# A graph layer's edge stage: half of TensorE's products moved ahead of two transposes, and a loop body of eight groups

**Trace summary.** How to read it: one execution, slowest core, us unless ns; L and a number is a source line. 1 busy time by engine, 2 the same in 40 slices (tenths; PEclk the granted TensorE clock), 3 DMA queues, 4 the chain that set the end, 5 groups by cost and what they waited for, 6 DMA issues and landing times. The chain is left out here.

```text
span 6987.4 us, 145368 instructions
## 1 busy us (share of the span) xinstructions
PE 5239.1 (75%) x25669; PEld 4157.0 (59%) x25671; DVE 4996.9 (72%) x16299; ACT 3796.2 (54%) x11067; POOL 3912.8 (56%) x4602
## 2 busy tenths in 40 slices
PE   7466666666666666799989777777878777866499
PEld 5345454555455452599965566666666666654398
DVE  5677777777777777433346788898888888978622
ACT  4344444444444444433321688888888888864133
POOL 4576666666666664100011677777777777754122
PEclk9677777777777776799999899999999999987699
DMA  5444444444444445311135788888888888865211
GB/s 147 111 127 117 115 116 115 117 120 113 118 116 120 117 115 180 110 54 54 54 107 186 262 288 287 288 287 288 286 288 286 289 286 289 287 217 188 76 54 47
DMA packets 625037, 1191.88 MB, mean 171 GB/s; under 512 B 109668, under 2 KB 336856, under 8 KB 624438
## 3 DMA queue, kind: packets, MB, share of 16 engines
q0 software_dynamic: 235392, 727.07, 34.1%
q1 hardware_dynamic: 283524, 310.13, 14.5%
q10 hardware_dynamic: 105778, 151.69, 6.8%
HBM read 1051.00 MB, written 137.48 MB: 170 GB/s over the span
## 5 line engine op out<-in xcount | busy, mean ns | idle before, releaser
L710 POOL DMA_INDIRECT e_R<-hq_d,e_idx x1664 | 1626.9, 978 | 788.5 <-issue 488.9
L1790 POOL DMA_INDIRECT h_R<-qv_d,h_idx x1856 | 1757.3, 947 | 555.1 <-issue 524.8
L1841 PE MATMUL h_pA<-h_R,h_OH 128*128 128x256 f32 x3712 | 1025.2, 438 | 491.5 <-ACT h_OH L1890 394.6
L797 PE MATMUL e_pA<-e_R,e_W 128*128 x3712 | 1313.6, 530 | 33.2 <-issue 18.9
L1841 PEld LDWEIGHTS h_pA<-h_R,h_OH 128*128 128x128 f32 x3712 | 800.7, 221 | 714.8 <-ACT h_OH L1890 396.4
L797 PEld LDWEIGHTS e_pA<-e_R,e_W 128*128 128x128 f32 x3712 | 1005.6, 278 | 268.1 <-issue 51.8
L1826 PE MATMUL h_pK<-h_kt,h_OHT 128*128 128x256 f32 x3712 | 849.6, 381 | 21.7 <-DMA h_kt<-k_d 13.3
L1826 PEld LDWEIGHTS h_pK<-h_kt,h_OHT 128*128 128x128 f32 x3712 | 704.3, 191 | 129.5 <-DVE h_prod L1918 20.4
L1890 ACT ACTIVATE h_OH<-h_OH,h_ssum,h_minus 128x128 f32<-128x128 f32 x1856 | 739.5, 480 | 7.8
L1918 DVE TENSOR_TENSOR h_prod<-h_pK,h_R 128x1024 f32<-128x1024 f32 x464 | 561.9, 1220 | 237.5 <-DMA h_R<-qv_d,h_idx 220.4
L827 ACT ACTIVATE e_W<-e_OH,e_w 128x128 f32<-128x128 bf16 x1856 | 567.3, 388 | 7.5
(11 more groups left out here) (343 smaller groups left out, 8994.5 us busy)
## 6 DMA issues: line engine op xcount, KB each, us to landing
h_kt<-k_d SPq DMA_DIRECT2D x928, 128.0 KB
e_drow<-drow_d ACTq DMA_DIRECT2D x232, 256.0 KB
h_drow<-drow_d SPq DMA_DIRECT2D x232, 256.0 KB, 5.8
h_R<-qv_d,h_idx POOLq DMA_INDIRECT x1856, 5.0
e_R<-hq_d,e_idx POOLq DMA_INDIRECT x1664
x_d<-f_x SPq DMA_DIRECT2D x98, 256.0 KB, 3.1
gxrow<-x_d SPq DMA_DIRECT2D x98, 256.0 KB, 2.6
qv_d<-p_qvk ACTq DMA_DIRECT2D x98, 256.0 KB, 2.1
```

The costliest lines, as they stand in the source:

```text
L710: g.indirect_dma_start(R[:, r, j, :], None, s.hq_d[:, :], bass.IndirectOffsetOnAxis(ap=idx[:, cycle, r, j:j + 1], axis=0)).then_inc(m_g[k] ...
L797: last = pe.matmul(pA[:, u % 2, half, n % 2, :], W[:, u % 2, n * CH + j, :], R[:, ds(slots[n], 1), j, 0:D], start=j == 0, stop=j == CH - 1)
L1790: g.indirect_dma_start(R[:, r, n // CH, n % CH, :], None, s.qv_d[:, :], bass.IndirectOffsetOnAxis(ap=idx[:, k, r, n:n + 1], axis=0)).then_ ...
L1841: last = pe.matmul(pA[:, n // 2, n % 2, :], OH[:, u % 2, n * CH + j, :], R[:, u % DEEP, n, j, D:], start=j == 0, stop=j == CH - 1)
```

**Old kernel.**

- time, median of 3 runs: 6988.35 us (6983.66 to 6991.24)
- the profiled execution: 6989.18 us; its span is 6987.4 us
- PE busy: 5239.1 us (75%)
- DVE busy: 4996.9 us (72%)
- ACT busy: 3796.2 us (54%)
- POOL busy: 3912.8 us (56%)
- 1000 to 2500 us, inside the stage: PE 983.50, DVE 1126.34, ACT 714.72, POOL 1005.37 us busy; granted PE clock 0.75

**Computes.**

```python
def _L0_gnn_ref(x, Wv, bv, wq, bq, wk, bk, src, dst):
    h = x @ Wv + bv
    q = h @ wq + bq
    k = h @ wk + bk
    e = q[src] + k[dst]
    c = jnp.where(e > 0, e, 0.2 * e)
    m = jax.ops.segment_max(c, dst, num_segments=n)
    ex = jnp.exp(c - m[dst])
    s = jax.ops.segment_sum(ex, dst, num_segments=n)
    attn = ex / s[dst]
    msg = h[src] * attn[:, None]
    return jax.ops.segment_sum(msg, dst, num_segments=n)
```

**Patch.**

`RING` goes from 4 to 8, so that the loops of PE, ACT and DVE over the groups of this stage have bodies of eight groups. In PE's step the first half of the products of group b moves in front of the transposes of the maxima of group b + 1; the second half stays behind them. VectorE's and ScalarE's order within a step is as it was.

```diff
-RING = 4
+RING = 8
 ...
                     totals(i, u)
+                    sums(i, u, 0, slots)
                     if left != 0:
                         turn_maxima(*after(i, u, RING))
-                    sums(i, u, 0, slots)
                     sums(i, u, 1, slots)
```

**After the run.** Run time went up by 2.3%.

The changed kernel takes 7145.39 us (median; 7142.73 to 7150.04), the kernel before 6987.86 us in the same comparison: 157.5 us more, a ratio of 1.0226 with a 95% interval of 1.0209 to 1.0244. The prediction was 7330 us, between 7200 and 7440 us: the direction came true, the size was less than half of what was forecast.

What follows compares the result with a forecast made beforehand. The prediction took VectorE to bound the first edge stage: 6988 us, plus 447 us for later maxima, minus 104 us for fewer loop turns, gives 7331 us. It forecast 7330 us, between 7200 and 7440 us.

Steps and rivals of the forecast that it cites:

- VectorE bounds the stage, and PE's wait for the maxima was slack: First edge stage: VectorE sets the pace, PE waits for it; removing PE's wait for the maxima gains nothing.
- Eight products take 3.4 us, so that the transposes start 3.9 us after the totals' start: Ordinary group on PE: eight products ahead take 3.4 us, delaying the transposes from 1538.48 to about 1540.7 us.
- rows for 2.7 and for 3.9 us: Alternative times for the eight products: 2.7 us gives about 7190 us in all, 3.9 us about 7430 us.
- way to the other side: PE at full clock from the first product: 0.3 us lost a group, 6945 us; faster by over 0.2% had 0.06.
- L937 follows the transposes by 1.14 us, now as before: VectorE's L937 keeps its 1.14 us distance behind the transposes, so it starts at 1541.8 us, 2.2 us later.
- 447 us forecast: Loss from VectorE's later maxima in the first edge stage: 203 of 232 groups at 2.2 us each.
- 29 loop turns fewer give back 104 us: Loops of eight groups make 29 turns in place of 58; at 3.6 us of VectorE each, 104 us come back.
- The turn hides the products in one group of eight: At a loop turn the products fit under VectorE's 3 us of idling, so only 203 of 232 groups pay.

**Why the direction was right and the size was not.**

The main cause of the measured 157.5 us: VectorE sets the pace of this stage, and the changed order lets it wait for products that it does not need. Its wait in front of the shifts (L937), for the transposed maxima, rose from 280.6 to 568.9 us over the launch; its waits at loop turns (L920) fell from 210.1 to 88.5 us. The sum of the two, +167 us, is the outcome but for about 13 us of the span's 153.5. With the longer loops alone, PE's order as before, the kernel took 6865.6 us; with the new order alone, in loops of four, 7215.1 us.

**VectorE bounds the stage, and PE's wait for the maxima was slack: right.** That wait went from 322.7 us to 20.2 us in the window from 1000 to 2500 us, and PE's wait for the splits grew from 156.0 to 404.5 us. The kernel became slower although an engine lost its largest wait. With a quarter of the products ahead of the transposes the time was 6857.9 us, with none 6865.6, with half 7145.4, with three quarters 7441.5, all in loops of eight: nothing is lost as long as what stands ahead fits into the time in which VectorE makes its maxima and waits for them anyway, and beyond that a further quarter costs 287 and then 296 us.

**Eight products take 3.4 us, so that the transposes start 3.9 us after the totals' start: right, with luck in the exact size.** In the 141 groups between 600 and 2400 us that are not at a loop turn, that distance has a median of 3.99 us and a mean of 3.89 us: 0.42 us to the first product and 3.47 us from there to the transposes. The prediction's own terms, 0.35 us of totals and 3.4 us, make 3.75 us, and its 1540.7 us for the transposes holds 0.14 us more. It had rows for 2.7 and for 3.9 us, and none for the 3.4 us between them that it took. Its way to the other side, a full clock from the first product on, did not happen: the eight products come after PE's idle stretch, at a granted clock of 0.50 in the group shown, with the following eight at 0.93, and in none of the 141 groups was their mean clock above 0.70. The Trainium skill ("TensorE: Matmul & The Clock Gate", Part 1: The HAM clock gate) says that the array's clock is halved when it has idled and released by sustained work. The shares of 0.50 and 0.93 agree with it.

**L937 follows the transposes by 1.14 us, now as before: wrong, and this is the step that failed.** Before, L937 came 2.81 us after the totals' start: 1.67 us to the transposes and 1.14 us more. The prediction put 3.9 us in place of the 1.67 and kept the 1.14, so 2.2 us were lost in each of 203 groups, the 232 less the 29 at loop turns. But 1.14 us was the distance in a group in which PE stood waiting for the maxima. In the 141 groups where products ran right up to the transposes, the mean is 0.48 us, while at loop turns, where PE waits again, it is still 1.22 us. The 0.66 us between, in 203 groups, are 134 us of the 447 us forecast. It is the size of one term, not the mechanism.

With the measured values the sum closes. With the longer loops alone L937 comes 2.87 us after the totals' start, the mean of 160 groups that are not at a turn, so a group loses 3.89 + 0.48 - 2.87 = 1.50 us, and 203 groups 305 us. VectorE's wait in front of L937 is up by 304 us against that run (264.8 to 568.9 us) and the time by 280 us: VectorE's waits at turns in front of L920 are 15 us shorter with the new order (103.5 to 88.5 us), and its waits for ScalarE in front of L985 8 us (18.4 to 10.6 us). Why these two shrink is open.

Where the 0.66 us go, the rows show. Where PE had to wait, L937 starts 1.29 us after the end of the instruction that makes the maxima (1538.33 to 1539.62 us in the kernel before), and with a quarter of the products ahead 1.39 us (1528.45 to 1529.84 us), although the transposes there started 0.89 us after that end, and 0.15 us after it in the kernel before. So the larger part of the 1.14 us counts from the maxima and not from the transposes. In all 1000 groups between 600 and 2400 us of the six traces, L937 comes no sooner than 1.27 us after the end of the maxima's instruction and no sooner than 0.41 us after the start of the transposes; in nine groups of ten it comes within 0.11 us of the later of the two, and always within 0.4 us. With half of the products ahead it is the second that decides. What passes on the chip in either time no run took apart. The recorded length of the transposes, 0.26 to 0.37 us, shows none of this. The Trainium skill ("Perfetto Trace Analysis", Tensor Engine Instruction) says that PE's ends in a profile are estimates and that the semaphore goes up only once PSUM has acknowledged the writes. That fits the 0.9 us between the recorded end of the transposes and L937 in the kernel before (1538.74 to 1539.62), though not why it shrinks.

**29 loop turns fewer give back 104 us: right, a little low.** With loops of eight alone the kernel took 6865.59 us in place of 6988.59: 123 us, 4.2 us for a turn where the wait in front of L920 had shown 3.6. VectorE's wait there fell by 107 us in that run; the remaining 16 us are as large as the fall in front of L937. In the kernel after, the pause is 3.49 us in the group shown, and no wait for another engine is recorded for it. But the trace of the DMA queues shows instructions being fetched. This is the instruction queue's row of the kernel before in the pause of 3.06 us that ends at 1526.90 us (packets, MB, share of 16 engines):

```profile
q14 instruction: 1, 0.01, 0.9%
```

Each of the 43 pauses of that kernel between 600 and 2400 us holds exactly one such packet of 8 KB, and VectorE goes on 1.25 to 1.69 us after it has landed, with a median of 1.61 us, while the pauses are 2.88 to 4.76 us long. The trace does not say for which engine a packet is. The Trainium skill ("Runtime: NRT & Kernel Launch", Instruction fetch mechanics) says that instructions are fetched ahead in sequence and that a taken branch to code no longer held makes the engine wait for a fetch. A pause at each turn, with such a packet in it and half as often with half the turns, agrees; no run changed the fetch alone.

**The turn hides the products in one group of eight: right.** At a turn L937 waits 1.19 us for the transposes (mean of 20 turns), and 1.20 us before the change. With the new order in loops of four, where a quarter of the groups is covered so, the order cost 226.5 us, in loops of eight 280 us.

**What to carry to other kernels.**

Before moving work in front of a handoff, ask whose wait it removes: a wait of an engine that does not set the pace is room to be filled up to its length, and here nearly every microsecond beyond it was charged to the engine that does. Move as much as fits: here a quarter of the products was free and a half cost 4% against the same loops without the move. And price a handoff from both of its ends: how long after the input is made the reader starts, and how long after the engine between them starts. A distance that was read where that engine stood waiting holds the first price, and cannot be added behind work that is put in front of it.

**What the runs showed of the hardware that was not expected.**

The way from the start of two small transposes on PE to the VectorE instruction that reads them was 1.14 to 1.23 us in the groups shown in which PE had stood waiting for their input, and 0.48 us (mean) behind eight products. Behind four products it was 1.20 us where the transposes started within 0.2 us of the end of their input, and 0.52 us where they started 0.8 to 1.0 us after it; from the end of the input it was 1.35 and 1.41 us in these two cases. Each of 43 pauses at a loop turn of the kernel before ended 1.25 to 1.69 us after an 8 KB packet of the instruction queue had landed. Doubling a loop's body from four to eight groups, with not one instruction of a group changed, was worth 123 us of 6988.59 us, more than any reordering tried here.
